# Taking a unit's maxima after the first mask operation of the next unit, in a quantised cross-attention kernel

## The diff under test

From the second block on VectorE masks the first head of a unit before it takes the maxima of the unit before, and the other three heads after. The drop at a block's first pair is taken after the last maxima of the block before, as it must be, and so also stands behind that first mask. The first block keeps its order, and so does the very last unit.

```diff
-            def mask_unit(u):
+            def mask_unit(u, heads=range(HEADS)):
...
-                for r in range(HEADS):
+                for r in heads:
...
             for p in range(ALL_PAIRS):
                 s, q = p // PAIRS, p % PAIRS
-                if q == 0 and s >= 1:
-                    take_drop(s - 1)
-                mask_unit(2 * p)
-                if p >= 1:
+                first, rest = range(1), range(1, HEADS)
+                if s == 0:
+                    mask_unit(2 * p)
+                    if p >= 1:
+                        turn(2 * p - 2)
+                    unit_min(2 * p)
+                    mask_unit(2 * p + 1)
+                else:
+                    mask_unit(2 * p, first)
+                    if p > PAIRS:
+                        unit_min(2 * p - 1)
+                    if q == 0:
+                        take_drop(s - 1)
+                    mask_unit(2 * p, rest)
                     turn(2 * p - 2)
-                unit_min(2 * p)
-                mask_unit(2 * p + 1)
+                    mask_unit(2 * p + 1, first)
+                    unit_min(2 * p)
+                    mask_unit(2 * p + 1, rest)
                 if q == 1 and s >= 1:
                     fold_sums(s - 1)
                     fold(s - 1)
...
                 if p >= 1:
                     turn(2 * p - 1)
-                unit_min(2 * p + 1)
+                if s == 0 or p == ALL_PAIRS - 1:
+                    unit_min(2 * p + 1)
                 wo_step(p - WO_STEP)
```

## The computation

```python
q = _w8a8_linear(x, wq, bq).reshape(B, N, H, D).transpose(0, 2, 1, 3)
k = (cond @ wk.T + bk).reshape(B, L, H, D).transpose(0, 2, 1, 3)
v = (cond @ wv.T + bv).reshape(B, L, H, D).transpose(0, 2, 1, 3)
scores = jnp.einsum('bhnd,bhld->bhnl', q, k) * inv_sqrt_d + mask[:, None]
attn = jax.nn.softmax(scores, axis=-1)
o = jnp.einsum('bhnl,bhld->bhnd', attn, v)
...
return _w8a8_linear(o, wo, bo)
...
x = x + _L0_xattn_ref(_layernorm(x, axis=-1), ctx_2048, mask_BxSxS2_ff0, ...)
x = x + _L0_attn_ref(_layernorm(x, axis=-1), ...)
x = x + _L0_ffn_ref(_layernorm(x, axis=-1), ...)
```

## Baseline

| | |
|---|---|
| time, median of 3 | 940.95 us (940.71 to 942.32) |
| profiled execution | 942.3 us, span 940.6 us |
| TensorE busy | 910.7 us (97%) |
| VectorE busy | 675.3 us (72%) |
| ScalarE busy | 588.9 us (63%) |
| GpSimd busy | 367.4 us (39%) |

### Its profile

The page is one execution under the profiler, slowest core; times in us unless marked ns, Lnnn a source line. Parts: engine busy times, 40 slices in busy tenths (PEclk is TensorE's granted clock), DMA queues, the critical chain, the costliest instruction groups (busy, mean ns, idle before and its releaser), DMA issues. The chain is left out here.

```text
span 940.6 us, 27594 instructions
## 1 busy us (share of the span) xinstructions
PE 910.7 (97%) x10826; PEld 645.5 (69%) x10833; DVE 675.3 (72%) x1665; ACT 588.9 (63%) x1556; POOL 367.4 (39%) x1021
## 2 busy tenths in 40 slices
PE   4999999999999999999999999999999999788998
PEld 4767677777777777777777777777776665445886
DVE  6577586667666766676667666766679988856885
ACT  5366675666666666666666666666667766443874
POOL 3234442443244324432443244324434333201796
PEclk9999999999999999999999999999999999998999
DMA  8211211111111111111111111111111101692691
GB/s 228 97 46 47 35 47 46 55 27 47 47 55 27 47 46 55 28 47 46 55 27 46 46 54 29 46 47 55 27 47 46 23 5 45 225 350 78 221 354 41
DMA packets 85650, 69.18 MB, mean 74 GB/s; under 512 B 55424, under 2 KB 75792, under 8 KB 82064
## 3 DMA queue, kind: packets, MB, share of 16 engines
q1 hardware_dynamic: 85136, 67.41, 24.1%
q10 hardware_dynamic: 384, 0.00, 0.0%
HBM read 67.14 MB, written 0.26 MB: 72 GB/s over the span
## 5 line engine op out<-in xcount | busy, mean ns | idle before, releaser
L810 ACT ACTIVATE prob<-prob,neg_max 128x384 f32<-128x384 f32 (+2 forms) x576 | 329.7, 576 | 42.1 <-DVE neg_max L1078 41.8
L1058 DVE CUSTOM_DVE_ANT_0 prob<-bank_s,mask_sb,neg_max 128x384 f32<-128x384 f32 (+2 forms) x288 | 155.8, 579 | 174.6 <-PE bank_t L507 162.7
L1070 DVE STREAM_TRANSPOSE probT<-prob 128x1536 f32<-128x1536 f32 (+3 forms) x145 | 234.4, 1616 | 0.7 <-ACT prob L810 0.7
L981 POOL COPY nm_raw<-nm_raw 64x4 f32<-64x4 f32 x144 | 26.3, 183 | 341.2 <-issue 306.3
L1058 DVE CUSTOM_DVE_ANT_0 prob<-bank_t,mask_sb,neg_max 128x384 f32<-128x384 f32 (+2 forms) x288 | 155.2, 577 | 0.0
L942 POOL TENSOR_TENSOR c_lo<-raw,c_hi 128x512 fp32r<-128x512 f32 (+1 forms) x96 | 123.2, 1294 | 75.9 <-ACT c_hi L776 75.9
L986 POOL COPY nm_raw<-nm_raw 32x8 f32<-32x8 f32 x576 | 105.4, 183 | 33.5
L507 PE MATMUL bank_t<-k_ring,q_sb 32*32 32x384 f32 (+1 forms) x2048 | 111.8, 480 | 0.0
L507 PE MATMUL bank_s<-k_ring,q_sb 32*32 32x384 f32 (+1 forms) x2048 | 109.8, 480 | 1.3 <-DVE nm_raw L1058 1.3
L810 ACT ACTIVATION_READ_ACCUMULATOR prob<-prob,neg_max 128x1 f32 x576 | 109.2, 190 | 0.0
L536 PEld LDWEIGHTS bank_o<-probT,v_ring 128*32 128x32 f32 x3200 | 84.1, 110 | 21.8 <-issue 19.9
(11 more groups left out here) (240 smaller groups left out, 1566.8 us busy)
## 6 DMA issues: line engine op xcount, KB each, us to landing
raw<-in_ctx_rest SPq DMA_DIRECT2D x24, 1024.0 KB, 4.9
expert<-in_wg SPq DMA_DIRECT2D x16, 512.0 KB, 5.9
expert<-in_wu SPq DMA_DIRECT2D x16, 512.0 KB, 6.9
expert<-in_wd SPq DMA_DIRECT2D x16, 512.0 KB, 9.1
mask_sb<-in_mask SPq DMA_DIRECT2D x112, 48.0 KB, 2.3
wk_nat<-in_wkT SPq DMA_DIRECT2D x4, 256.0 KB, 6.4
wv_nat<-in_wvT SPq DMA_DIRECT2D x1, 1024.0 KB, 8.4
wq_nat<-in_wq SPq DMA_DIRECT2D x4, 256.0 KB, 7.9
```

The source lines that it names most:

```text
L810: nc.scalar.activation(held, held, ACT.Exp, bias=neg_max[s % 2][:, n:n + 1], scale=-1.0, accum_out=row_sum[s % 2][:, n:n + 1]).then_inc(pr ...
L981: nc.gpsimd.tensor_copy(held[0:2 * Q, 1, heads], held[2 * Q:P, 0, heads]).then_inc(quarter_moved, 1)
L1058: nc.vector.tensor_tensor_reduce(out=prob[u % PROB_SLOTS][:, r, 0:w], in0=ps_head[r][:, 0:w], in1=mask_sb[:, t, 0:w], scale=-1.0, scalar=n ...
L1070: nc.vector.transpose(probT[:, pair_slot(p), a:b, 0:tiles_of(s), Q * (u % 2):Q * (u % 2 + 1)], prob[u % PROB_SLOTS][:, a:b, 0:cols_of(s)] ...
```

## Expected

TensorE was taken to bound the kernel from 109 to 773 us, VectorE's cycle the last block. Eight cycles about 0.4 us shorter give 3.2 us: 940.95 - 3.2 = 937.7 us, range 936.2 to 939.3.

## Measured

New time over old: 0.9984, so close to no change.

The kernel takes 940.33 us (median of 22 runs) against 941.75 us before (22 runs): ratio 0.9984, 95% interval 0.9976 to 0.9991, so 1.5 us faster (0.8 to 2.3), where 3.2 us were forecast. The 937.7 us of the forecast were counted from 940.95 us, the median of three runs; the kernel before took 941.75 us in 22 runs, so 0.8 us of the distance between 937.7 and 940.33 us comes from the starting value. The profiled execution has a span of 938.7 us.

The account below looks back on a forecast made before the run.

Parts of the forecast that it names:

- First failed step: From 109 to 773 us: TensorE bounds the kernel, so VectorE's order hardly matters there; no time gained or lost.
- slower rival: At eight block starts the later drop delays its chain, TensorE stalls 0.5 us each: 945 us; chance of slower 0.03.
- Second failed step: Last block: a mask fills VectorE's 0.38 us wait, cycle falls from 3.37 to 2.95 to 3.0 us, about 0.4 less.
- eight cycles, not ten: Last block, up to the last maxima: TensorE holds some cycles up, so 3.2 us are gained, not the full 4.
- move up rigidly: Behind the last unit's maxima: exponentials, transpose, product and tail come earlier by the whole gain, 3.2 us.

## Review

### Why the prediction was wrong

The forecast was 3.2 us less; measured were 1.5 us less (ratio 0.9984, 0.9976 to 0.9991), 0.16%, and the forecast had given a change of less than 0.2% a chance of 0.11. The place and the direction were right: in the last block VectorE had waited 0.38 us a unit for GpSimd, that wait is now filled with a mask operation, and the ten units up to the last one take 2.35 us less. That is the cause of the gain. It is 0.85 us short of the forecast, and another 0.82 us are lost ahead of it. So two steps failed, by about the same amount. (The time of 937.7 us is also off by its start, 940.95 us from three runs, where 22 runs gave 941.75 us.)

**First failed step: "from 109 to 773 us TensorE bounds the kernel, so VectorE's order hardly matters there", a term put at nothing.** It cost 0.82 us: from block 7's first mask to the sixth unit of the last block it is 98.63 us in both traces of the changed kernel, against 97.81 us before. Up to block 7 the step holds: at 676 us the two kernels still agree within 0.02 us. It fails in the second half of block 7, where fewer projections stand between the scores, and at the start of the last block. With the new order only from the third pair of the last block on, the same distance is 97.86 us, the last unit's first mask comes another 0.8 us earlier, and the kernel takes 937.94 us (ratio 0.9962, 0.9946 to 0.9977). The misreading came from one row, TensorE busy for 92.00 of 92 us in the middle of the kernel, taken for all blocks. TensorE shows 100% in block 7 as well, so that figure doesn't tell them apart. Two others would have: block 7 takes 76.4 us where block 6 takes 94.2 us, and VectorE is busy for 65.95 and 66.12 us of them, 86% against 70%.

The 0.82 us have two parts. The first is the maxima's new place. They had been free: from the transpose's start to the next mask it is 1.92 us with the maxima between them and without. Set between two masks they cost about 0.09 us a unit, so VectorE takes 4.17 us a unit instead of 4.07 us, while TensorE makes scores every 3.80 us in both kernels. VectorE falls behind within four units, and the scores ahead of TensorE's next product then wait for the masks: 1.01 us from the scores' start to the product, 0.86 us before. Over the last nine units of block 7 that comes to 0.48 us (the first six had gained about 0.14 us). With the new order in all blocks but the last, and the drop at the last block's start in its old place, the distance of 97.81 us became 98.28 us.

The second part is the drop of the maxima at the last block's start. It came 1.13 us later: 0.36 us because the block began late, 0.41 us by the mask put ahead of it, and most of the rest because the maxima before it had stood 0.32 us ahead of that mask. The factor, its spread (2.60 us) and the quarter copies follow the drop in a chain, and the first unit's maxima came 1.14 us later. With the drop, and the maxima it needs, put back ahead of the first mask the distance fell from 98.63 to 97.92 us, so its place is worth 0.71 us. The two parts don't add up, because with the drop in its old place the new mask order gains 0.32 us between the last block's first mask and its sixth unit (21.11 against 21.43 us), which pays for most of the loss in block 7. The forecast had named this chain as its slower rival, with 0.5 us at each of eight block starts; seven of the eight cost nothing, the last one did.

**Second failed step: the cycle's term was mis-sized, a saving of 0.4 us a unit where it is 0.28 us.** The wait of 0.38 us for GpSimd went as forecast, but the first mask of a unit reuses the slot that the transpose right ahead of it reads, and now had to wait for that transpose's completion: 1.38 us from start to start for a transpose of 1.24 us. Before, this wait lay under the one for GpSimd. The cycle is four masks of 1.62 us, 0.09 us for the maxima and these 1.38 us, 3.09 us in all; the forecast had put in the transpose's duration of 1.24 us. With a fourth slot, so that the mask needs an older transpose, it starts 1.16 us after the transpose's start: the wait costs 0.22 us a unit. The Trainium skill, in "Perfetto Trace Analysis", section "DVE / Act Engine Instruction", puts the reported end of a VectorE instruction at the acknowledged write and the semaphore's push, and the moment at which waiters see it after that; the 0.14 us between the transpose's end and the mask's start fit that order. The Trainium skill, in "VectorE: DVE Perf Modes", section "The DRAIN you can't avoid", tells of eight copies that took the same time with a semaphore after each as with one at the end; for a mask behind a transpose the two differ here, 1.38 us with the wait and 1.16 us without, and for this case the measurement decides.

**Partly right, as to TensorE:** the forecast counted eight cycles, not ten, because TensorE would hold some up. At the real cycle of 3.09 us it held up only one of the last ten, to 3.42 us. With the fourth slot and a shorter cycle it held up three of the last seven, by 0.15 to 0.56 us, and the seven took 21.63 us, where 2.93 us each would be 20.5 us (22.00 us in the changed kernel). So even a cycle of 2.95 us, as forecast, would have brought only some 0.4 us more in that stretch.

The sum as measured, in traces in which TensorE's clock did not fall in the last block: from the sixth to the last unit of the last block 33.64 us in the old order (in a kernel with the new order in earlier blocks only) and 31.29 us in the new one, 2.35 us gained; 0.82 us lost ahead of it; 1.53 us in all. That it meets the 1.5 us of the runs so closely is in part luck. Where TensorE's clock falls for about 3 us in the last block, as in the first pair of traces, the last unit's first mask comes only 0.95 us earlier, and the runs mix both cases: at a mean granted clock of 0.998 the change is worth 1.9 us, at 0.996 it is 1.1 us. The forecast had the rest of the kernel move up rigidly behind the last maxima. It does so up to the experts (0.85 us at the maxima, 0.86 us at 853 us); there the clock stayed low for longer in the trace of before (0.66 against 0.83 for 860 to 870 us), and the spans differ by 1.9 us. No run shows that this depends on the change.

### What to carry to other kernels

Before moving a small instruction, ask what it hides now: here the maxima sat in the shadow of a completion that the next instruction had to await anyway, and cost nothing where they were. Judge a change stage by stage by the spacing of one marker instruction in every block, not by busy shares of one block taken for all, and restrict a reordering to the stage whose cycle it shortens. When a serial chain over three engines hangs on an instruction, such as the drop here, even 0.4 us ahead of it can arrive whole at its end. And where executions of one kernel differ by more than the change is worth, compare them at equal mean clock.

### What the runs showed of the hardware

- A VectorE instruction that waits for the completion of the one just ahead starts 0.14 us after its reported end (1.38 us after the start of a transpose of 1.24 us); without the wait it starts 0.08 us before that end (1.16 us).
- A reduction of 16 elements a partition, reported as 0.14 us there, cost 0.00 us of VectorE's time behind a transpose whose completion the next mask needed, and 0.09 us between two masks (0.63 against 0.54 to 0.55 us from start to start).
- TensorE's clock fell from 2.4 to 1.2 GHz for about 3 us, from 776.4 to 777.4 us on, in three of the eight traces, and not in the other five (granted clock 0.83 and 1.00 for 773 to 783 us). In all eight TensorE had waited 0.53 to 0.54 us for a mask, until 774.2 to 775.4 us, and was busy otherwise, so that wait alone does not decide it. It cost 0.83 us in the order of before and 1.43 us in the new one.
- It fell again at or shortly ahead of the experts in seven of the eight traces (granted clock for 860 to 870 us: 0.66 in the kernel before, 0.83 in the changed one, 1.00 with the fourth slot). From the last unit's first mask to the end of the span it is 130.8 us without such a fall, 131.1 to 131.3 us with one, and 132.1 to 132.6 us where it fell twice or for twice as long. So a comparison of two single traces can be wrong by as much as the change itself.
